# Patch tiles of 128 partitions in an unrolled tokenise stage, and an earlier expert weight split

## What was changed

In tokenise the patch rows are cut into 98 tiles of 128 partitions in place of 112 tiles of 112; a turn takes seven tiles, or six where the border of its four images falls so, and the transposed sums go into a ring of eight turns. The loops over turns are unrolled on every engine, and the semaphore increments that marked turns on GpSimd and SyncE are gone. In the expert stage the maxima move to slots 0 to 2 of chunk one, the scale to slot 1 of chunk two, and the six pieces of the split to slots 3 and 5 of chunk two, 1, 3 and 5 of chunk three and 1 of chunk four (they were in slots 1, 3, 5 of chunks three and four). GpSimd's spreading of the maxima moves behind the gathers of the chunk before.

```diff
@@ -27,7 +27,8 @@
 NPAIR = BATCH // 2
 HEADS, DH = 12, 16
 KC, KP = 2, 96
-QUAD, QT, QP = BATCH // 4, 7, 112
+QUAD, QT = BATCH // 4, 7
+LOOP = 8
 QMAX = 127.0
 TINY = 1e-8
 EPS = 1e-5
@@ -153,14 +154,20 @@
             v.tensor_copy(kit.w_out[:], woint[:])
 
 
+def quad_tiles(q):
+
+
+    return range(-(-4 * NPATCH * q // 128), -(-4 * NPATCH * (q + 1) // 128))
+
+
 def tokenize_phase(kit, patches, txt, chan_w, h_d, qk_d, v_d, xt_d):
 
 
     nc = kit.nc
     with ExitStack() as ctx:
-        xin = kit.sb(ctx, "patch_in", [QP, QT, CHAN * 256], F32)
-        pooled = [kit.sb(ctx, f"pooled{b}", [QP, QT, CHAN], F32) for b in range(2)]
-        pooled_t = kit.sb(ctx, "pooled_t", [CHAN, QT * QP], F32)
+        xin = kit.sb(ctx, "patch_in", [128, QT, CHAN * 256], F32)
+        pooled = [kit.sb(ctx, f"pooled{b}", [128, QT, CHAN], F32) for b in range(2)]
+        pooled_t = kit.sb(ctx, "pooled_t", [CHAN, LOOP * 4 * NPATCH], F32)
         cw = kit.sb(ctx, "chan_weights", [CHAN, D], F32)
         w_in = kit.sb(ctx, "w_in_f32", [128, KC, 3 * D], F32)
         h = [[kit.sb(ctx, f"htok{p}{s}", [HALF, 4, D], F32) for s in range(2)] for p in range(2)]
@@ -201,11 +208,10 @@
         maxed = sem("maxed")
         h_out = [[sem(f"h_out{p}{s}") for s in range(2)] for p in range(2)]
         xt_out, qk_out, v_out = [[sem(f"{n}_out{s}") for s in range(2)] for n in ("xt", "qk", "v")]
-        pool_turn, sp_turn = sem("tk_pool_turn"), sem("tk_sp_turn")
         mx_ready, gmx_ready = sem("mx_ready"), sem("gmx_ready")
         block = ctx.enter_context(nc.Block())
 
-        patch_tiles = patches.rearrange("(q t p) x -> t q p x", t=QT, p=QP)
+        patch_tiles = patches.rearrange("(n p) x -> n p x", p=128)
         txt_pairs = txt.rearrange("(i s m) t e -> s i t m e", s=2, m=2)
         rows = lambda a: a.rearrange("(i s m t) e -> s i t m e", s=2, m=4, t=HALF)
         cols = lambda a: a.rearrange("(m p) (i s t) -> s i p m t", p=KP, s=2, t=PAIR)
...
@@ -253,7 +252,7 @@
                     sp.sem_inc(o[s], 16)
             load_text(0, 0, 0)
             turn(0, 0, 0)
-            with sp.Fori(0, QUAD // 2 - 1) as j:
+            for j in range(QUAD // 2 - 1):
                 turn(2 * j + 1, 1, j)
                 turn(2 * j + 2, 0, j + 1)
             turn(QUAD - 1, 1, QUAD // 2 - 1, False)
@@ -264,11 +263,9 @@
                     sp.wait_ge(o[s], 16 * (QUAD + 1))
         @block.gpsimd
         def _(pool):
-            with pool.Fori(0, QUAD) as i:
-                for t in range(QT):
-                    pool.wait_ge(pooled_ready, QT * i + t + 1)
-                    pool.sem_inc(pool_turn, 1)
-                    nc.gpsimd.dma_start(xin[:, t], patch_tiles[t][i]).then_inc(x_in[t], 16)
+            for n in range(quad_tiles(QUAD).start):
+                pool.wait_ge(pooled_ready, n + 1)
+                nc.gpsimd.dma_start(xin[:, n % QT], patch_tiles[n]).then_inc(x_in[n % QT], 16)
             pool.wait_ge(mx_ready, 1)
             nc.gpsimd.partition_all_reduce(gmx[:], mx4[:], 128, RMAX).then_inc(gmx_ready, 1)
 
@@ -281,10 +278,11 @@
             v.tensor_copy(w_in[0:KP], kit.w_in[0:KP]).then_inc(w_ready, 1)
 
             def pool_tile(q, odd, t):
-                v.wait_ge(x_in[t], 16 * q + 16)
+                n = quad_tiles(q)[t]
+                v.wait_ge(x_in[n % QT], 16 * (n // QT) + 16)
                 if t == 0:
                     v.wait_ge(pt_ready, q + 1)
-                v.tensor_reduce(pooled[odd][:, t], xin[:, t].rearrange("p (c x) -> p c x", c=CHAN), AX.X, ALU.add)\
+                v.tensor_reduce(pooled[odd][:, t], xin[:, n % QT].rearrange("p (c x) -> p c x", c=CHAN), AX.X, ALU.add)\
                     .then_inc(pooled_ready, 1)
 
             def norm_stats(i, s, p, u):
...
@@ -334,7 +332,8 @@
 
                 def pool_next(*tiles):
                     for t in tiles if not last else ():
-                        pool_tile(i + 1, 1 - odd, t)
+                        if t < len(quad_tiles(i + 1)):
+                            pool_tile(i + 1, 1 - odd, t)
                 pool_next(0, 1, 2)
                 if not first:
                     maxima(i - 1, 0)
...
@@ -366,17 +365,16 @@
         def _(pe):
             def transpose_pooled(q, odd):
                 pe.wait_ge(pt_copied, q + 1)
-                for t in range(QT):
-                    pe.wait_ge(pooled_ready, QT * q + t + 1 + QT)
-                    mm = pe.transpose(pt_ps[:, t // 4, t % 4 * QP:t % 4 * QP + QP], pooled[odd][:, t],
-                                      kit.ident[0:QP, 0:QP])
+                for t, n in enumerate(quad_tiles(q)):
+                    pe.wait_ge(pooled_ready, n + 1 + QT)
+                    mm = pe.transpose(pt_ps[:, t // 4, t % 4 * 128:t % 4 * 128 + 128], pooled[odd][:, t], kit.ident[:])
                 mm.then_inc(pt_ready, 1)
 
             def mix(i, s):
                 pe.wait_ge(pt_copied, i + 2)
                 pe.wait_ge(h_copied, 2 * i + s + 1)
                 for m in range(4):
-                    a = NPATCH * (2 * s + m // 2) + HALF * (m % 2)
+                    a = NPATCH * (4 * (i % LOOP) + 2 * s + m // 2) + HALF * (m % 2)
                     k = REST if m % 2 else HALF
                     mm = pe.matmul(h_ps[0:k, m // 2, m % 2 * D:m % 2 * D + D], pooled_t[:, a:a + k], cw[:],
                                    start=True, stop=True)
...
@@ -444,8 +442,11 @@
         def _(act):
             def copy_pooled(q):
                 act.wait_ge(pt_ready, q + 1 + 2)
-                act.copy(pooled_t[:, 0:4 * QP], pt_ps[:, 0, 0:4 * QP])
-                act.copy(pooled_t[:, 4 * QP:], pt_ps[:, 1, 0:3 * QP]).then_inc(pt_copied, 1)
+                tiles = quad_tiles(q)
+                a = tiles.start % quad_tiles(LOOP).start * 128
+                rest = (len(tiles) - 4) * 128
+                act.copy(pooled_t[:, a:a + 512], pt_ps[:, 0])
+                act.copy(pooled_t[:, a + 512:a + 512 + rest], pt_ps[:, 1, 0:rest]).then_inc(pt_copied, 1)
 
             def copy_h(i, s, p, u):
                 n = 2 * i + s
...
@@ -2023,6 +2024,8 @@
 
 X_LIFT, W_LIFT, H_LIFT = 2.0 ** 11, 2.0 ** 14, 2.0 ** -3
 EXPONENT = 0x7F800000
+LIFT_AT = (1, 1)
+SPLIT_AT = ((1, 3), (1, 5), (2, 1), (2, 3), (2, 5), (3, 1))
 
 
 def expert_phase(kit, x2_d, wg_t, wu_t, wd_t, out_d):
@@ -2152,8 +2155,6 @@
 
             def step(i, k):
                 n = LOCAL * i + k
-                if k % NCHUNK == 0 and coming(i, k) is not None:
-                    spread_max(*coming(i, k))
                 ahead = after(i, k, 3)
                 if exists(*ahead):
                     if ahead[1] % NCHUNK == 0:
@@ -2162,6 +2163,9 @@
                     pool.wait_ge(sc_ready, n + 1)
                     pool.sem_inc(pool_turn, 1)
                     gather(ahead[1])
+                new = after(i, k, 1)
+                if exists(*new) and new[1] % NCHUNK == 0 and coming(*new) is not None:
+                    spread_max(*coming(*new))
                 pool.wait_ge(o_ready, CH * n + CH + 2)
                 pool.sem_inc(pool_turn, 1)
                 scatter_add(k)
...
@@ -2282,8 +2287,8 @@
                         high_x(*far)
                     if new is not None:
                         silu(*new, f)
-                        if new[1] % NCHUNK >= 2 and f % 2 and coming(*new) is not None:
-                            high_weights(*coming(*new), 3 * (new[1] % 2) + f // 2)
+                        if (new[1] % NCHUNK, f) in SPLIT_AT and coming(*new) is not None:
+                            high_weights(*coming(*new), SPLIT_AT.index((new[1] % NCHUNK, f)))
                     if 1 <= f <= CH and old is not None:
                         scale_out(*old, f - 1)
 
@@ -2386,14 +2391,14 @@
                     if new is not None:
                         gate(*new, f)
                         prep = coming(*new)
-                        if f % 2 and prep is not None:
+                        if prep is not None:
                             q = new[1] % NCHUNK
-                            if q == 0:
-                                max_weights(*prep, f // 2)
-                            elif q == 1 and f == 5:
+                            if q == 0 and f < 3:
+                                max_weights(*prep, f)
+                            elif (q, f) == LIFT_AT:
                                 lift_weights(*prep)
-                            elif q >= 2:
-                                low_weights(*prep, 3 * (q % 2) + f // 2)
+                            elif (q, f) in SPLIT_AT:
+                                low_weights(*prep, SPLIT_AT.index((q, f)))
 
             for t in range(3):
                 max_weights(0, 0, t)
```

More of the change, by code:

```diff
@@ L217, in load_text @@
                     sp.wait_ge(h_out[p][s], 16 * u + 16)
-                    sp.sem_inc(sp_turn, 1)
                     sp.wait_ge(xn_ready, 2 * i + s + 1)
-                    sp.sem_inc(sp_turn, 1)
```

(9 more changed lines are left out.)

## What the kernel has to compute

```python
pooled = x.reshape(B, C, n, K, n, K).sum(axis=(3, 5))          # B=64, C=12, n=14, K=16
out = jnp.einsum('bcij,ce->bije', pooled, channel_weights)     # tokens of 192 features
h = jnp.concatenate([h, txt], axis=1)
h = h + attention(layernorm(h), w_in, w_out)                   # qkv = x @ wq_in.T with fake_quant
...
topk_score, topk_ids = jax.lax.top_k(scores.T, capacity)       # 16 experts
xg = x[topk_ids]
gate = jax.nn.silu(jnp.einsum('ecd,efd->ecf', xg, Wg))
up = jnp.einsum('ecd,efd->ecf', xg, Wu)
out = jnp.einsum('ecf,edf->ecd', gate * up, Wd) * topk_score[..., None]
y = zeros.at[topk_ids.reshape(-1)].add(out.reshape(-1, d))
```

## Where the time went without the edit

| | before |
|---|---|
| time, median of 3 runs | 5476.23 us (5456.28 to 5479.16) |
| profiled execution: its own time | 5455.89 us |
| profiled execution: span | 5454.3 us |
| busy in the span: TensorE, VectorE, ScalarE, GpSimd | 3499.4, 3921.5, 1835.6, 1164.4 us |
| DMA engines busy, tenths, first eight of 40 slices | 8 8 9 9 8 8 4 6 |
| GB/s moved, first eight of 40 slices | 211 257 253 256 243 225 125 158 |
| TensorE busy, tenths, last nine slices | 9 9 9 9 9 9 9 9 8 |

### Its profile

How to read it: one execution, slowest core, us unless ns; L and a number is a source line. 1 busy time by engine, 2 the same in 40 slices (tenths; PEclk the granted TensorE clock), 3 DMA queues, 4 the chain that set the end, 5 groups by cost and what they waited for, 6 DMA issues and landing times. The chain is left out here.

```text
span 5454.3 us, 82479 instructions
## 1 busy us (share of the span) xinstructions
PE 3499.4 (64%) x26643; PEld 2080.1 (38%) x26643; DVE 3921.5 (72%) x5353; ACT 1835.6 (34%) x2240; POOL 1164.4 (21%) x876
## 2 busy tenths in 40 slices
PE   2454645111111775799972373299996999999998
PEld 1232323000001553344430131167773555555555
DVE  5677665999997998334347876567776777777775
ACT  1121212211111996566666321011112333333333
POOL 1000000111111442000000000000003666666665
PEclk9677767555555555555555555599997999999999
DMA  8899884644441331222344464022223443344332
GB/s 211 257 253 256 243 225 125 158 119 116 116 123 34 94 91 53 84 95 93 105 146 125 115 189 100 1 63 62 62 59 82 75 77 66 70 75 75 61 60 35
DMA packets 428532, 606.17 MB, mean 111 GB/s; under 512 B 130268, under 2 KB 354824, under 8 KB 415816
## 3 DMA queue, kind: packets, MB, share of 16 engines
q1 hardware_dynamic: 307528, 394.99, 25.8%
q0 software_dynamic: 120832, 208.93, 17.7%
HBM read 405.69 MB, written 197.52 MB: 111 GB/s over the span
## 5 line engine op out<-in xcount | busy, mean ns | idle before, releaser
L637 PE MATMUL s_ps<-kb,qb 16*114 16x228 bf16 x1536 | 121.6, 414 | 659.5 <-DVE absmax L657 626.5
L2149 POOL DMA_INDIRECT out_dram<-ex_o,idx x256 | 488.6, 1909 | 120.3 <-issue 87.4
L2375 DVE SCALAR_TENSOR_TENSOR ex_h<-ex_u_ps,we_unit,ex_g 128x456 f32<-128x456 f32 x384 | 264.8, 690 | 254.0 <-ACT ex_g L2267 245.7
L2267 ACT ACTIVATE ex_g<-ex_g_ps,we_unit 128x456 f32<-128x456 f32 x384 | 245.8, 640 | 574.7 <-PE ex_u_ps L2215 572.0
L1100 ACT ACTIVATE cx_a<-cx_s_ps,scalars 114x1368 int16<-114x1368 f32 x256 | 356.7, 1400 | 188.0 <-PE cx_s_ps L1055 187.0
L656 DVE TENSOR_REDUCE rowmax<-s_ps 114x1824 f32 x192 | 393.1, 2047 | 14.8 <-PE s_ps L637 14.8
L287 DVE TENSOR_REDUCE pooled<-patch_in 112x12 f32<-112x3072 f32 x112 | 371.2, 3344 | 42.4 <-DMA patch_in<-in_patches_dram 42.4
L400 PE MATMUL qv_ps<-xt,w_in_f 96*96 96x456 f32 x512 | 287.5, 731 | 166.6 <-ACT xt L467 150.4
L657 DVE TENSOR_REDUCE absmax<-s_ps 114x1824 f32 x192 | 393.1, 2047 | 0.0
L2227 PE MATMUL ex_o_ps<-we_d_hi,ex_h_hi 128*114 128x192 f16 x1536 | 389.7, 254 | 2.7 <-DVE ex_h_lo L2380 2.7
L888 DVE TENSOR_REDUCE rowsum<-rs_e 114x1824 f32 x192 | 376.3, 2036 | 12.6 <-ACT rs_e L871 12.6
(11 more groups left out here) (332 smaller groups left out, 8941.2 us busy)
## 6 DMA issues: line engine op xcount, KB each, us to landing
patch_in<-in_patches_dram POOLq DMA_DIRECT2D x112, 1344.0 KB, 16.6
qk_columns<-qk SPq DMA_DIRECT2D x32, 684.0 KB, 9.0
qf<-qk_columns SPq DMA_DIRECT2D x256, 85.5 KB, 3.5
kf<-qk_columns SPq DMA_DIRECT2D x256, 85.5 KB, 3.7
context_t<-cx_out SPq DMA_DIRECT2D x32, 684.0 KB, 3.4
mo_c<-context_t SPq DMA_DIRECT2D x32, 684.0 KB, 4.0
h_tokens<-htok SPq DMA_DIRECT2D x32, 342.0 KB
x_columns<-xt SPq DMA_DIRECT2D x32, 342.0 KB
```

What stands on the lines that cost most here:

```text
L2149: nc.gpsimd.indirect_dma_start(out=out_d, out_offset=bass.IndirectOffsetOnAxis(ap=idx[x][:, q * CH + j:q * CH + j + 1], axis=0), in_=o[k % ...
```

## On the chip

New time over old: 0.956, so faster.

The changed kernel took 5233.16 us at the median of 4 runs (5221.16 to 5235.34), the kernel before 5471.45 us (median of 4). The ratio is 0.956, with a 95% interval of 0.954 to 0.959: 238 us faster. The profiled executions have spans of 5454.3 and 5231.3 us, 223 us apart; the rest is the spread of the kernel before, whose profiled execution was among its shorter ones.

A forecast was written before the change was run, and what follows sets the result against it. Transfers were taken nearly to bound tokenise, with VectorE second, and TensorE the expert stage. Sum: 5476 - 20 (reductions) - 30 (loads and buffers) - 40 (expert split) = 5386 us, range 5310 to 5445 us.

The forecast's parts named there:

- transfers bound the tokenise stage: Tokenise, about the first 900 us: transfers come close to being the limit, sixteen DMA engines busy at 8 to 9 tenths.
- the loads would quicken only somewhat: Tokenise patch loads: an even spread over partitions may quicken them somewhat; 30 us counted for this and the larger buffers.
- The buffers, which were to share in the 30 us: Tokenise: buffers holding an eighth more share one 30 us gain with quicker patch loads.
- 14 reductions fewer: Tokenise, VectorE: 14 x 3.344 = 46.8 us of work saved, 20 us counted because transfers bound much of the stage.
- ScalarE's wait for the x_columns stores: Tokenise: VectorE's long idle time, 195.8 us, goes back through ScalarE to undrained x_columns stores, 186.6 us.
- bigger loads would starve the stores further: Tokenise: part of the strongest way to a slower kernel, with longer code, ending near 5515 us; chance of slower 0.06.
- the unrolling counts nothing: Tokenise loops: unrolling removes turn semaphores off the path and lengthens the code; nothing in the sum.
- The other way to a slower kernel: Tokenise: longer code fetched through busy DMA engines stalls each turn, 16 by some 5 us or 80 us; slower 0.06.
- the earlier weight split takes the wait of 49.8 us away: Expert boundaries: TensorE's 49.8 us in 14 waits for the last split piece should go; 40 us counted net.
- The 10 us given back: Expert stage, chunk one: maxima crowd where VectorE already holds TensorE up for 11.5 us; 10 us deducted.

## Looking back

### Why the prediction was right in direction and wrong in size

The kernel became 238 us faster, from 5471 to 5233 us, where 90 us were forecast (5386 us, 5310 to 5445). The cause of most of it, about 180 us, is the rate of the patch loads: loads over 128 partitions move 390 GB/s when nothing else runs, loads over 112 move 227 GB/s. The earlier weight split in the expert stage brought 45 us. The rest, some 13 us, is the distance of the kernel before's profiled execution from its median, in no stage.

1. **That transfers bound the tokenise stage: right.** With all else as in the new kernel, 98 reductions included, but each tile loaded as 112 + 16 partitions, the time went from 5233 back to 5441 us, and the stage from 735.5 to 945.0 us.

2. **That the loads would quicken only somewhat, 30 us with the larger buffers: this is the step that failed.** The stage became 180.5 us shorter with the new loads, and 209.5 us longer again when only the loads were split as 112 + 16. The hint was read and then talked down: a patch load over 112 partitions landed in 16.6 us while a load of half the size over 128 took 4.0 us, and the difference was put down mostly to other traffic. But over 128 partitions the patch load, now larger, landed in 10.7 us in the same stage. The stretch with almost no other traffic was there to be asked: from 22 to 60 us the kernel before moved 238 GB/s at 96.2% of the engines' time, so the loads were slow by themselves. The busy share hid that. It counts the time that packets take, and slow packets fill it as well as fast ones: 0.93 at 227 GB/s and 0.93 at 390 GB/s in the bursts with nothing else running. Read as "the engines are full", it seems to say that the same bytes must take the same time. The bytes per busy time had to be compared between shapes of load. The buffers, which were to share in the 30 us, hold a seventh more (128 rows for 112, not an eighth), and with the loads split as 112 + 16 they were as large and gained nothing.

3. **That 14 reductions fewer, 46.8 us of VectorE, are worth 20 us: wrong, they are worth nothing that was measured as long as the loads are slow.** With 98 reductions and loads of 112 + 16 partitions tokenise took 945.0 us; with 112 reductions and loads of 112 it took 934.5 us, and 916.0 us in the kernel before. The first of these also issues 98 small loads more, which may hide part of a gain; how much was not measured. With the slow loads VectorE waited 245.5 us in the kernel before for ScalarE ahead of the maxima and 42.4 us for patches, so that work saved there can turn into waiting. The 46.8 us may help now that VectorE is busy for 562 of 735.5 us; loads of 128 partitions with 112 reductions were not run, so how the 180 us would share between the two there stays open.

4. **That ScalarE's wait for the x_columns stores, and VectorE's behind it, belong to the same limit: right, but they were given no price of their own, and most of the gain came by them.** ScalarE waited 186.6 us for these stores before; with the fast loads that drops out of its waits, and with the loads split as 112 + 16 it is back with 187.6 us. VectorE's wait for ScalarE ahead of the maxima went from 245.5 to 70.9 us, 174.6 us less, while its wait for the patches themselves went only from 42.4 to 11.4 us, 31.0 us less. That these 31.0 us lie so near the 30 us counted for the loads is luck: the larger effect of the loads was on the stores beside them. Against it stands a new wait of 70.9 us for text tokens, whose loads landed in 18.6 us at the median in place of 7.0. The prediction named as a way to a slower kernel that bigger loads would starve the stores further; the opposite came. The stores and the loads use the same sixteen engines; how the one delays the other inside them no run isolates.

5. **That the unrolling counts nothing: right within the spread of the runs.** Unrolled, with tiles of 112 and the new expert stage, the kernel took 5433 against 5465 us, 26 to 57 us less, and the expert gain of 45 us lies in that interval. The other way to a slower kernel that the prediction named, longer code fetched through busy engines at 16 turns of 5 us, did not come; a loss of some 10 to 20 us, as the stage's 934.5 against 916.0 us would have it, is neither shown nor excluded.

6. **That the earlier weight split takes the wait of 49.8 us away and is worth 40 us: right in the wait and near in the size, the size in part by luck.** The expert stage went from 1330.0 to 1285.2 us, and with its old form put back the kernel took 42 us more (5275 us). The 10 us given back were put where nothing was lost: with the maxima crowded into chunk one, TensorE's waits for VectorE's gated values went from 11.5 to 8.3 us (the row counts them over the whole stage, not in chunk one alone). Instead TensorE waits for gathered rows, 61.0 us in 12 times against 40.1 us in one, 20.9 us more. And 12.3 us came that the prediction had not counted: TensorE's busy time fell from 1218.2 to 1205.9 us for the same 8960 products, at a mean granted clock of 0.97 in place of 0.96, both close to the upper of its two levels (2.4 GHz); no run here isolates why. The four together, 49.8, 3.2 and 12.3 us less and 20.9 us more, make 44.4 of the 44.8 us. Why rows now come late is not shown either. GpSimd, which gathers them, waits for landed scatters in the new expert stage, but it waited as long for them ahead of idx before (50.0 us in 15 times):

```profile
POOL idx L2132 <- DMA out_dram<-ex_o,idx: 49.7, 15, 3.6
...
POOL out_dram L2152 <- DMA out_dram<-ex_o,idx: 8.4, 2, 4.2
```

### What to carry to other kernels

A DMA share near 0.9 tells that the engines are occupied, not that they are fast: divide bytes by busy time in a stretch with one kind of transfer, and compare the figure between shapes of transfer. Load large tiles like these over all 128 partitions even if the natural row count divides otherwise; here the stage gained 180 us with the ring that tiles across the images' borders need. When a transfer becomes faster, look also at who waits for the other transfers beside it: here that was worth more than the wait for the loads. Before pricing fewer instructions on an engine, ask whether that engine waits for the very transfers that the change touches.

### What the runs showed of the hardware

Loads of 12288 bytes a partition, with nothing beside them, moved 390 GB/s over 128 partitions, 227 over 112, 244 over 112 placed from 16 on, 226 over 96, 199 over 120 and 193 over 64. So 120 partitions, 94% of the full height, ran at half the full rate and below 96 and 112. Over 112 partitions with 6144 bytes in each it was 261 GB/s. From SyncE's queue it was 393 GB/s over 128 and 279 over 112, the latter with some stores in the same stretch. The packets were of 12288 bytes over 128 and over 112 alike. The DMA share was 0.91 to 0.99 in all of them. Each burst was measured once; the 390 and 227 GB/s have a second witness in the first 60 us of the two kernels, 407 and 238 GB/s. The runs give the rates and not the mechanism.
